# Value products and other work of attention's steps as pairs of 64-row products, and slots 0 and 1 in turns

### What is the reference?

```python
x = _layernorm(x + attn(x, W_qkv, W_o))       # causal, 16 heads of 64, rope, S = 4096, B = 4, D = 1024
x = _layernorm(x + ffn(x, ternary_weight))    # x quantized to 8 bits, one 1024 x 1024 product, bias
```

### What was edited?

`ITERS` takes iterations of slot 1 and slot 0 in turns for the first 16; four of them have a buffer at a time (each K and V buffer is used in two halves), and loads come three iterations ahead. A value product of 128 rows becomes two of 64 rows: the upper half of the keys for one head beside the lower half for the other head, into different banks; in the other "way" the heads are exchanged. Two steps' units of the same way stand together (`av(s - 2, True)`, `av(s - 1, False)`), and `turn` waits until the earlier products in the other way are done. Two pieces of other work are taken together in the same manner, first in way 0, then in way 1, each way being 64 rows of piece p beside the other 64 rows of piece p + 1; only the transposes stay as they were. `exp_b` has 6 buffers in place of 4, `q_run` 4 in place of 2; `kraw` moves into a part of `attn_n` that is not yet used. The order of VectorE's evictions, copies and rotations is moved accordingly. The projections ahead of the steps and the end of the kernel keep their products.

```diff
-ITERS = [(sl, j) for sl in range(NSLOT) for j in range(NPAIR)]
+ITERS = [(0, 0), (0, 1)]
+for _j in range(6):
+    ITERS += [(1, _j), (0, _j + 2)]
+ITERS += [(1, 6), (1, 7)] + [(sl, j) for sl in (2, 3) for j in range(NPAIR)]
+FIRST = [min(it for it, (sl, _) in enumerate(ITERS) if sl == k) for k in range(NSLOT)]
+LAST = [max(it for it, (sl, _) in enumerate(ITERS) if sl == k) for k in range(NSLOT)]
+SHORT = 16
+BUF = [(it % 2, 16 * (it % 4 // 2)) if it < SHORT else (it % 2, 0) for it in range(len(ITERS))]
+KSEM = [it % 4 if it < SHORT else it % 2 for it in range(len(ITERS))]
+KNTH = [KSEM[:it].count(KSEM[it]) + 1 for it in range(len(ITERS))]
+HAD = [it - 4 if it < SHORT else it - 2 for it in range(len(ITERS))]
...
+SLOTS, JOB = [], []
+_p = UPFRONT
+while _p < NOVER:
+    if PIECES[_p][0] == "T":
+        _new = [(2, _p, k) for k in range(NITEM["T"])]
+    else:
+        _new = [(way, _p, k) for way in range(2) for k in range(NITEM[PIECES[_p][0]])]
+    JOB += [(len(SLOTS), len(SLOTS) + len(_new))]
+    SLOTS += _new
+    _p += 1 if PIECES[_p][0] == "T" else 2
+AT = {p: k for k, (way, p, n) in reversed(list(enumerate(SLOTS)))}
...
+MARKS = [(0, 0), (72, AT[120]), (156, AT[160]), (NSTEP, len(SLOTS))]
+M = [0]
 for (_s0, _m0), (_s1, _m1) in zip(MARKS[:-1], MARKS[1:]):
-    M += [_m0 + (_m1 - _m0) * (s - _s0) // (_s1 - _s0) for s in range(_s0, _s1)]
-M.append(MARKS[-1][1])
-DONE = [[p for p in range(UPFRONT, NOVER) if M[s] < ITEM0[p + 1] <= M[s + 1]] for s in range(NSTEP)]
-STEP_OF = {p: s for s in range(NSTEP) for p in DONE[s]}
+    _jobs = [(b, e) for b, e in JOB if _m0 <= b < _m1]
+    _size = [max(e - b, 4) for b, e in _jobs]
+    _cut = [_s0 + (_s1 - _s0) * sum(_size[:k]) // sum(_size) for k in range(len(_jobs) + 1)]
+    for (_b, _e), _c0, _c1 in zip(_jobs, _cut[:-1], _cut[1:]):
+        _w = [{0: 0.6, 1: 1.4}.get(s - STEP0[UN[2 * s][0]], 1.0) for s in range(_c0, _c1)]
+        M += [_b + int((_e - _b) * sum(_w[:k + 1]) / sum(_w) + 0.5) for k in range(len(_w))]
+DONE = [[p for k in range(M[s], M[s + 1]) for way, p0, n in SLOTS[k:k + 1]
+         if (way, n + 1) in ((1, NITEM[PIECES[p0][0]]), (2, 2)) for p in ((p0,) if way == 2 else (p0, p0 + 1))]
+        for s in range(NSTEP)]
...
-        q_run = [sb(f"q_run{i}", [128, 512], BF16) for i in range(2)]
-        exp_b = [sb(f"exp_b{i}", [128, 1024], BF16) for i in range(4)]
+        q_run = [sb(f"q_run{i}", [128, 512], BF16) for i in range(4)]
+        exp_b = [sb(f"exp_b{i}", [128, 1024], BF16) for i in range(6)]
...
+            kv_load(2)
+            kv_load(3)
             for s in range(NSTEP):
-                nxt = UN[2 * s][0] + 1 if first_unit(s) else 0
-                if 1 < nxt < len(ITERS) and ITERS[nxt][1] > 0:
-                    kv_load(nxt)
+                it = UN[2 * s][0]
+                nxt = 0
+                if first_unit(s) and 1 <= it < SHORT - 3:
+                    kv_load(it + 3)
+                if first_unit(s) and SHORT - 1 <= it < len(ITERS) - 1:
+                    nxt = it + 1
...
+            pairs = [0]
+            def half(p, k, h):
+                kind, i, q, e = PIECES[p]
+                bank, r = bank_of(p), slice(h * 64, (h + 1) * 64)
+                place = dict(tile_position=(h * 64, 0), skip_group_check=True)
+                new = (h == 0) == (p == pair_of(p))
+                if kind == "K":
+                    mm = te.matmul(bank, w_k[q][r, k * 256 + e * 128:k * 256 + (e + 1) * 128],
+                                   x_T[i % 2][r, k * 512:(k + 1) * 512],
+                                   start=(new and k == 0), stop=(not new and k == 7), **place)
...
+                return mm
...
+            def slot(m):
+                way, p, k = SLOTS[m]
+                kind = PIECES[p][0]
+                if way == 2:
+                    item(ITEM0[p] + k)
+                    return
+                if k == 0 and way == 0:
+                    ready(p)
+                    ready(p + 1)
+                    pairs[0] += 1
+                if k == 0 and way == 1:
+                    te.wait_ge(s_pair, pairs[0])
+                low, high = (p, p + 1) if way == 0 else (p + 1, p)
+                if kind == "Q":
+                    for ic in (2 * (k % 4), 2 * (k % 4) + 1):
+                        half_q(low, k, 0, ic)
+                        mm = half_q(high, k, 1, ic)
+                else:
+                    half(low, k, 0)
+                    mm = half(high, k, 1)
+                if k == NITEM[kind] - 1:
+                    mm.then_inc(s_pc, 2) if way else mm.then_inc(s_pair, 1)
...
-            def av(u):
-                it, n = UN[u]
-                bi, sl = it % 2, ITERS[it][0]
-                if n == 0:
-                    te.wait_ge(s_vr[bi], 16 * (it // 2 + 1))
-                    if it >= 1:
-                        te.wait_ge(s_cp, 2 * it)
-                if n >= NU[sl] - 6:
-                    te.wait_ge(s_mask, 6 * it + n - (NU[sl] - 6) + 1)
-                else:
-                    te.wait_ge(s_exp, u + 1)
-                for b, (t, c0, nc_, off) in enumerate(UNITS[sl][n]):
-                    last = n == NU[sl] - 1 and b == 1
-                    place = dict(start=(n == 0), stop=last, skip_group_check=True)
-                    for hh in range(2):
-                        w0 = t * 192 + hh * 64
-                        mm = te.matmul(pAS[hh][:, c0:512], v_run[bi][:, w0:w0 + 128],
-                                       exp_b[u % 4][:, hh * 512 + off:hh * 512 + off + nc_], **place)
-                mm.then_inc(s_av, 1)
...
+            way, turns = [0], [0]
+            first_way = {}
+            def turn():
+                way[0] = 1 - way[0]
+                te.wait_ge(s_way, turns[0])
+            def av(t, second):
+                assert not second or way[0] != first_way[t]
+                first_way[t] = way[0] if not second else first_way[t]
+                for u in (2 * t, 2 * t + 1):
+                    it, n = UN[u]
+                    (bi, t0), sl = BUF[it], ITERS[it][0]
+                    if n == 0 and not second:
+                        te.wait_ge(s_vr[KSEM[it]], 16 * KNTH[it])
+                        if it >= 1:
+                            te.wait_ge(s_cp, 2 * it)
+                    if n >= NU[sl] - 6:
+                        te.wait_ge(s_mask, 6 * it + n - (NU[sl] - 6) + 1)
+                    else:
+                        te.wait_ge(s_exp, u + 1)
+                    blocks = UNITS[sl][n]
+                    for b, (t_, c0, nc_, off) in enumerate(blocks):
+                        for k in range(2):
+                            hh = k ^ way[0]
+                            r = slice(k * 64, (k + 1) * 64)
+                            w0 = (t0 + t_) * 192 + hh * 64
+                            mm = te.matmul(pAS[hh][:, c0:512], v_run[bi][r, w0:w0 + 128],
+                                           exp_b[u % 6][r, hh * 512 + off:hh * 512 + off + nc_],
+                                           start=(n == 0 and not second),
+                                           stop=(second and n == NU[sl] - 1 and b == len(blocks) - 1),
+                                           tile_position=(k * 64, 0), skip_group_check=True)
+                    if second:
+                        mm.then_inc(s_av, 1)
+                    elif u % 2:
+                        mm.then_inc(s_way, 1)
+                        turns[0] += 1
             for m in range(ITEM0[UPFRONT]):
                 item(m)
@@ -460,21 +607,37 @@
             for s in range(NSTEP):
                 scores(2 * s)
                 scores(2 * s + 1)
-                swap = s >= 2 and first_unit(s - 1)
-                if swap:
-                    for m in range(M[s], M[s + 1]):
-                        item(m)
-                if s:
-                    av(2 * s - 2)
-                    av(2 * s - 1)
-                if not swap:
-                    for m in range(M[s], M[s + 1]):
-                        item(m)
-            av(2 * NSTEP - 2)
-            av(2 * NSTEP - 1)
-            for m in range(M[NSTEP], len(ITEM)):
+                r = s - STEP0[UN[2 * s][0]]
+                fill = range(M[s], M[s + 1])
+                if s and r == 0:
+                    turn()
+                    av(s - 2, True)
+                    av(s - 1, False)
+                    for m in fill:
+                        slot(m)
+                    turn()
+                    av(s - 1, True)
+                elif r == 1:
+                    for m in fill:
+                        slot(m)
+                    av(s - 1, False)
+                else:
+                    if s:
+                        turn()
+                        av(s - 2, True)
+                        av(s - 1, False)
+                    for m in fill:
+                        slot(m)
+            turn()
+            av(NSTEP - 2, True)
+            av(NSTEP - 1, False)
+            for m in range(ITEM0[NOVER], ITEM0[NOVER + 1]):
+                item(m)
```

(126 more changed lines are left out.)

17 lines of the change are left out of this document (8 added, 9 removed).

### What did one profiled run look like?

The page is one execution under the profiler, slowest core; times in us unless marked ns, Lnnn a source line. Parts: engine busy times, 40 slices in busy tenths (PEclk is TensorE's granted clock), DMA queues, the critical chain, the costliest instruction groups (busy, mean ns, idle before and its releaser), DMA issues.

```text
span 906.1 us, 16652 instructions; the slowest of 8 cores (895.6 to 906.1 us)
## 1 busy us (share of the span) xinstructions
PE 838.6 (93%) x4772; PEld 365.2 (40%) x4772; DVE 442.9 (49%) x914; ACT 666.6 (74%) x926; POOL 20.5 (2%) x42
## 2 busy tenths in 40 slices
PE   3899999889999999999999999999999999999787
PEld 1355455433443343334543333333333333333333
DVE  2233532667555446442555433654543454444686
ACT  1333333678887888888888888889988889889575
POOL 4000000000000000000000000000000000000000
PEclk9999999989999999999999999999999999999988
DMA  8998854845573446434347618412342404411122
GB/s 129 153 184 195 200 145 142 188 108 159 162 175 88 140 146 124 169 105 155 125 72 249 150 67 285 169 68 103 145 146 71 169 1 169 169 48 47 45 73 93
DMA packets 49721, 120.71 MB, mean 133 GB/s; under 512 B 3939, under 2 KB 34787, under 8 KB 45028
## 3 DMA queue, kind: packets, MB, share of 16 engines
q1 hardware_dynamic: 44164, 98.58, 32.8%
q0 software_dynamic: 5472, 21.07, 14.9%
HBM read 107.16 MB, written 33.55 MB: 155 GB/s over the span
## 4 chain that ended last, share of the span: by engine, by line
PE 74%; DMA 9%; issue 6%; DVE 4%; ACT 4%; POOL 1%; DVEq 0%; ACTq 0%; SPq 0%; another core or an unknown queue 0%; POOLq 0%
PE pAS L453 24%; PE pSC L430 15%; PE pFl L390 11%; PE pFl L386 7%; PE pFl L398 6%; DMA w_v<-wvT 5%; PE pFl L411 4%; ACT exp_b L568 4%; PE pFl L402 4%; DMA v_run<-v_scr 1%; PE pSC L411 1%; DMA q_run<-q_scr 1%; DVE avs L726 1%; DMA q_scr<-krot 1%; PE pSC L402 1%
## 5 line engine op out<-in xcount | busy, mean ns | idle before, releaser
L568 ACT ACTIVATE exp_b<-pSC 128x1024 bf16<-128x1024 f32 (+2 forms) x576 | 516.3, 950 | 92.4 <-PE pSC L430 87.3
L453 PE MATMUL pAS<-exp_b,v_run 128*128 128x512 bf16 (+7 forms) x1280 | 279.4, 345 | 14.9 <-DVE exp_b L748 7.7
L430 PE MATMUL pSC<-q_run,k_run 64*128 64x512 bf16 (+7 forms) x1280 | 185.5, 345 | 17.2 <-ACT exp_b L568 9.2
L453 PEld LDWEIGHTS pAS<-exp_b,v_run 128*128 128x128 bf16 x1280 | 98.2, 98 | 146.0 <-issue 78.8
L386 PE MATMUL pFl<-x_T,w_k 128*128 128x512 bf16 x512 | 124.8, 384 | 14.8 <-DMA x_T<-x_kvT 12.5
L430 PEld LDWEIGHTS pSC<-q_run,k_run 64*128 64x128 bf16 x1280 | 59.0, 93 | 168.2 <-issue 159.9
L390 PE MATMUL pFl<-w_v,x_T 128*128 128x512 bf16 x512 | 121.7, 379 | 0.9 <-DMA w_v<-wvT 0.9
L386 PEld LDWEIGHTS pFl<-x_T,w_k 128*128 128x128 bf16 x512 | 49.0, 99 | 72.5 <-issue 21.6
L642 DVE TENSOR_TENSOR rcos<-kraw,cs_b 128x1024 bf16<-128x1024 bf16 (+1 forms) x64 | 35.7, 559 | 82.0 <-ACT kraw L490 48.8
L390 PEld LDWEIGHTS pFl<-w_v,x_T 128*128 128x128 bf16 x512 | 48.9, 98 | 57.4 <-issue 2.9
L490 ACT CAST kraw<-pFl 128x512 bf16<-128x512 f32 x48 | 27.9, 586 | 58.0 <-PE pFl L386 35.4
(11 more groups left out here) (79 smaller groups left out, 437.8 us busy)
## 6 DMA issues: line engine op xcount, KB each, us to landing
v_scr<-v_stg SPq DMA_DIRECT2D x8, 1536.0 KB, 7.4
v_run<-v_scr SPq DMA_DIRECT2D x8, 1536.0 KB, 7.8
v_run<-v_scr SPq DMA_DIRECT2D x8, 1152.0 KB, 7.6
x_T<-x_kvT POOLq DMA_DIRECT2D x8, 1024.0 KB, 10.8
k_scr<-krot SPq DMA_DIRECT2D x32, 256.0 KB, 4.9
y<-x_own SPq DMA_DIRECT2D x16, 512.0 KB, 6.8
k_run<-k_scr SPq DMA_DIRECT2D x8, 1024.0 KB, 5.2
out<-y SPq DMA_DIRECT2D x16, 512.0 KB, 2.9
```

The lines of the kernel that those rows point to most:

```text
L430: mm = te.matmul(pSC[u % 2][:, e * 512 + off:e * 512 + off + nc_], k_run[bi][r, t * 128:(t + 1) * 128], q_run[bi][r, c0:512], start=True, ...
L453: mm = te.matmul(pAS[hh][:, c0:512], v_run[bi][:, w0:w0 + 128], exp_b[u % 4][:, hh * 512 + off:hh * 512 + off + nc_], **place)
L568: sc.activation(exp_b[u % 4][:].rearrange("p (e c) -> p e c", e=2)[:, :, 0:w], pSC[u % 2][:].rearrange("p (e c) -> p e c", e=2)[:, :, 0:w] ...
```

### How long did it take before?

| | before |
|---|---|
| median of 3 runs (lowest) | 908.63 us (903.88) |
| profiled execution's own time, its span on the slowest core | 907.73 us, 906.1 us |
| TensorE busy | 838.6 us (93%), 4772 products |
| ScalarE busy | 666.6 us (74%), of it exponentials 516.3 us, 576 of 950 ns |
| VectorE busy | 442.9 us (49%) |
| value products, scores | 279.4 us and 185.5 us, 1280 each |
| VectorE's copy of one bank of value sums (L726) | 685 ns each |
| ScalarE's logarithm and inverse of value sums (L509) | 443 ns each |
| chain that ended last | PE 74%, DMA 9%, issue 6%, DVE 4%, ACT 4% |

### What did the forecast say?

The prediction took TensorE as the limit in the attention steps (busy 95.43 of 100 us, ScalarE 86.50) and summed 908.6 - 63 + 15 + 10 - 5 = 866 us, range 848 to 900.

### Faster or slower?

Change in run time: +5.4%.

The changed kernel takes 954.89 us (median of 4 runs, 952.58 to 956.47) against 907.27 us for the kernel before: 1.0536 of its time, 95% interval 1.0489 to 1.0583. It is 48 us slower. Some executions of any of these kernels are slowed on part of the chip (of the kernel before, one took 951.16 us), and ratios and intervals leave such executions out.

What follows compares the result with a forecast made beforehand.

Steps and rivals of the forecast that it cites:

- -63 us for passing: TensorE in attention steps: surplus between 64-row and 128-row products goes, 0.22 us a step, 63 us over 288 steps.
- +15 for ScalarE: Steps where a logarithm of value sums joins two exponentials: ScalarE needs 2.38 us against 2.2, 15 us given back.
- +10 for the queue and the turns: Turns between the two ways, two banks emptied at once and the copy of the value sums: 10 us more.
- -5 for the order of slots: First iterations: alternating slots 0 and 1 spreads short iterations and their mask waits, 5 us less.
- All of it lies on TensorE's path; over 288 steps that is 63 us: Attention steps: the whole 0.22 us saved per step shortens TensorE's path, TensorE being the limit at 95.43 of 100 us.
- some 100: Number of steps in which a logarithm joins two exponentials and ScalarE runs 0.1 to 0.2 us over 2.2.
- The turns between the two ways, two banks emptied at once and the copy of the value sums may take 10 us more: Costs of the paired scheme, with two of 0.69 us noted at the copy of the value sums: 10 us together.
- a passing price: Between 64-row and 128-row products: a nearly fixed surplus, 0.14 us at scores and 0.08 at other work each step.
- The rival, that 0.29 us is the price of a pair itself: 64-row pairs: ten would need 2.9 us a step, 0.48 more, kernel about 1045 us; chance of slower 0.17.

### Why was the prediction wrong?

The main cause of the slowdown is that two pieces of other work now end at the same time in the only two PSUM banks such work has, so TensorE stands while VectorE works through its queue: two evictions of 0.69 us with 0.69 us of statistics between them, and, between iterations, more statistics ahead of the copy of the value sums. With evictions cut to an eighth of their columns (V pieces to a quarter) the kernel took 919.99 us, 35 us less than the changed kernel; with only the statistics moved behind evictions and copy, nothing left out, 930.77 us, 24 us less; with both 907.2 us, 1.0023 of the time before. Of the 48 us lost some 46 are thus put down to this queue. The kernel before was not run with short evictions, and its own waits of this kind come to some 15 us, so what the evictions alone give back is an upper bound; the 24 us of the order have no such doubt. TensorE's standing around other work, from starts in the traces of core 2, shows the same: 10.0 us in the kernel before, 81.1 in the changed one, 39.2 with both remedies.

The prediction added up -63 us for passing, +15 for ScalarE, +10 for the queue and the turns, and -5 for the order of slots: 43 us less, where 48 more were measured. Two steps failed.

- **"All of it lies on TensorE's path; over 288 steps that is 63 us", with 15 us set down for ScalarE**, was the larger miss: a net gain of 48 us was forecast, and with the queue relieved as above the kernel took 1.0023 of the time before, so none of it was paid out. TensorE was busy 95% of the time, but ScalarE already set the pace in many steps: in the kernel before ScalarE stood less than 0.1 us in 72 of the 207 steps from step 80 on, at 2.40 us each on the median, and with the queue relieved in 104. Steps with a logarithm or inverse of value sums beside their exponentials took 2.42 us before and 2.43 then (medians from step 80 on); there are 134 of them in all, where the prediction had some 100. TensorE's gain ahead of scores and value products came back as other waits: inside the scores, where the second unit waits for the buffer that the exponential frees, 56.1 us for 36.5, and around other work 39.2 for 10.0. When full exponentials of slots 2 and 3 were cut to three quarters of their columns, the pair kernel with short evictions gained some 32 us, the kernel before 22. Which part of the missing gain is due to ScalarE's pace and which to waits that could be removed wasn't isolated.
- **"The turns between the two ways, two banks emptied at once and the copy of the value sums may take 10 us more"** was too small by 25 to 36 us: 35 us came back with short evictions, 46 with the statistics out of the way too. The prediction counted two copies of 0.69 us. It didn't look at what stands between them on VectorE, nor that the next pair begins right in the next step, while a single piece before had the length of a whole other piece for its eviction. The Trainium skill ("TensorEngine Tiling (Array Packing)") says of such tiling that it speeds up TensorE but not the emptying of PSUM (PSUM Bottleneck), and that row tiling increases the pressure on PSUM (Gotcha 1). The runs agree, with the numbers above. The turns between the ways inside pairs of pieces, which no run took out by themselves, cost TensorE 14 us of standing: 0.33 us in 42 of the 62 pairs of pieces, where the second way follows the first with nothing between.

What else the prediction had said:

- That a passing price exists and goes away was right, and so was its size. It was read as 0.22 us a step; the medians over the steps are 0.111 us into 128-row products and 0.099 us back, 0.21 together, and next to nothing of it is left in the changed kernel. The Trainium skill ("TensorEngine Tiling (Array Packing)", Key Properties) says that a change of tiling mode drains TensorE; this trace agrees, at about 0.21 us for the two changes of a step.
- The rival, that 0.29 us is the price of a pair itself, was wrong: a pair streams in 0.215 us. The kernel became slower by another way, which the prediction had not named as one.
- The clock was no part of the prediction. The mean granted clock fell from 0.99 to 0.976 and 0.978 by die; core 2 showed 1.2 GHz in the second step of every other iteration of slot 3, after TensorE had stood for banks and sums, and in slot 3 no longer once the statistics were moved (0.989 and 0.990 by die). It is a consequence of the waits and makes them dearer.
- Slots 0 and 1 in turns were to bring 5 us. With the slots in order again and all else as changed the kernel took 957.24 us, against 954.89: nothing measurable either way.
- Value products and other work were both needed for the passing to go. With the other work alone put back the kernel took 919.8 us (1.0135 of before); with the value products alone put back 1.0826 of before, since the waits for banks stayed and passing was paid as well. The first of the two is 12 us slower than the kernel before; value products in two ways are the likely cause, but no run separates them from what else stayed.

### What carries over to other kernels?

Before two accumulations are run side by side, count the banks: if both fill at the same time and no third one is free, double buffering is lost, and the length of the consumer's whole queue, not of its evictions alone, can come to stand on TensorE's path. Put evictions and copies that free PSUM first in their engine's order and everything that only reads SBUF behind them; here that order alone was worth 24 us on an engine under half busy. A saving on the busiest engine is worth at most the distance to the next engine's pace in the same step, and that is to be read step by step, not from the average: here the averages were 95% and 87%, yet a third of the steps of slots 2 and 3 left ScalarE no idle time.

### What did the hardware show that was not expected?

A passing between 64-row and 128-row products costs on both sides, 0.111 us into 128 rows and 0.099 us back (medians over the steps of the kernel before), and between groups of 64-row pairs with different operands 3 to 18 ns are left. A 64-row pair of 512 columns takes 0.215 us from start to start, as one 128-row product of 512 columns does (0.216). Where the second way of a pair of pieces waits for the last product of the first, TensorE stood 0.33 us (median of 42 places). TensorE's clock fell to its lower level in a step where it had stood for 1.21 and 1.28 us with products between, and two pairs of value products then took 0.81 us for 0.43.
